# Feed-forward part of a post-norm layer: tile 2 loaded and measured among the last scores, subtractions on GpSimd, another order of stages

### What does this kernel compute?

```python
# x (2, 8192, 1024) f32; 16 heads of 64
q, k, v = rope(x @ Wq + bq), rope(x @ Wk + bk), x @ Wv + bv
ctx = softmax(q k^T / 8) v
x1 = layernorm(x + ctx)
prev = x1 shifted down by one row, zeros first
xr = mu_r * x1 + (1 - mu_r) * prev
xk = mu_k * x1 + (1 - mu_k) * prev
r = sigmoid(xr @ W_r.T)
y = r * (square(relu(xk @ W_k.T)) @ W_v.T)
out = layernorm(x1 + y)
```

### What does the change do?

- Tile 2's context is loaded in four pieces and its x rows through five buffers instead of three while the last 64 chunks of scores run; GpSimd adds and VectorE measures three of the four pieces there, the fourth at the block's start.
- The inputs of R and K are made as x1 shifted difference times mu plus the previous row: GpSimd subtracts once for both R and K (`tail_dx`), VectorE mixes (`mix`); ScalarE's `scaled` is gone.
- Tile 2's normalisation and the draining of its transposes go from ScalarE to VectorE.
- T2 is put ahead of O0, T3 ahead of R2, and the orders of ScalarE and VectorE follow; the output's means of odd and even tiles have memory of their own.

```diff
--- before
+++ after
+    late_at = {max(NCH - 64 + 16 * i + 18, done["fT", 15] + 3 + i): i for i in range(4)}
...
+                    sp.wait_ge(n_add, 8)
+                    if k > 0:
+                        sp.wait_ge(n_out[k - 1], 32)
+                sp.dma_start(out=nb[k % 5], in_=x_own_d[(8 + k) * 128:(9 + k) * 128, :]
+                             ).then_inc(xs_in[k % 5], 16)
+
+            def load_late(i):
+
+                sp.wait_ge(s_done, NCH - 64 + 16 * i + 16)
+                sp.wait_ge(cx_out[0], 16 * (NQU // 2))
+                sp.dma_start(out=x1_2[:, i * D:(i + 1) * D],
+                             in_=ctx_sp[(8 + i) * 128:(9 + i) * 128, :]
+                             ).then_inc(cs2_in[i], 16)
 
...
+                if g in late_at:
+                    load_late(late_at[g])
+                    load_xs(late_at[g])
+                    if late_at[g] == 3:
+                        load_xs(4)
...
+            def late_add(i):
+                pool.wait_ge(xs_in[i], 16)
+                pool.wait_ge(cs2_in[i], 16)
+                ap = x1_2[:, i * D:(i + 1) * D]
+                pool.tensor_tensor(ap, nb[i], ap, ALU.add).then_inc(f_add, 1)
...
+                if late_at.get(g - 10, 3) < 3:
+                    late_add(late_at[g - 10])
...
+            def late_stats(i):
+                dve.wait_ge(f_add, i + 1)
...
+                dve.drain()
+                dve.tensor_scalar(mv[:, 2 * i:2 * i + 1], mv[:, 2 * i:2 * i + 1], -1.0,
+                                  None, ALU.mult).then_inc(f_mv, 1)
 
...
+                if late_at.get(g - 15, 3) < 3:
+                    late_stats(late_at[g - 15])
...
-    ORDER = [("R", 0), ("K", 1), ("O", 0), ("T", 2), ("R", 1), ("O", 1), ("R", 2),
-             ("K", 2), ("T", 3), ("O", 2), ("R", 3), ("K", 3), ("O", 3)]
+    ORDER = [("R", 0), ("K", 1), ("T", 2), ("O", 0), ("R", 1), ("O", 1), ("T", 3),
+             ("R", 2), ("K", 2), ("O", 2), ("R", 3), ("K", 3), ("O", 3)]
...
             def load_xs(k):
-                if k >= 3:
-                    sp.wait_ge(f_add, k - 2)
-                m = 8 + k
-                sp.dma_start(out=nb[k % 3], in_=x_own_d[m * 128:(m + 1) * 128, :]
-                             ).then_inc(xs_in[k % 3], 16)
+                sp.wait_ge(f_add, k - 4)
+                sp.dma_start(out=nb[k % 5], in_=x_own_d[(8 + k) * 128:(9 + k) * 128, :]
+                             ).then_inc(xs_in[k % 5], 16)
...
                 sp.wait_ge(n_out[b], 32)
-            sp.wait_ge(g_mm, use["fT", 15] + 1)
...
                 load_xs(k)
-            sp.wait_ge(s_done, NCH)
-            sp.wait_ge(cx_out[0], 16 * (NQU // 2))
-            load_ctx(2)
             sp.wait_ge(g_ev, NUSE)
             sp.wait_ge(v_done, NQU)
+            sp.wait_ge(cx_out[1], 16 * (NQU // 2))
+            sp.dma_start(out=x1[3].rearrange("p (s d) -> p s d", s=4),
+                         in_=ctx_sp[3 * 512:4 * 512, :]
+                         .rearrange("(s p) d -> p s d", p=128)).then_inc(cg_in, 16)
             load_x1(0)
-            sp.wait_ge(cx_out[1], 16 * (NQU // 2))
...
-            for k in range(3, 8):
-                load_xs(k)
...
         def _(act):
-            def normalise(j):
+            def root(j):
                 act.wait_ge(f_mv, 4 * (j - 2) + 4)
                 act.activation(lnv, mv2[:, :, 1], AF.Ln, bias=epsv_sb[:, 0:1], scale=1.0)
                 act.drain()
-                act.activation(rstd, lnv, AF.Exp, bias=0.0, scale=-0.5)
+                act.activation(rstd, lnv, AF.Exp, bias=0.0, scale=-0.5).then_inc(f_root, 1)
...
 
             def x1T_out(j):
-                if j == 3:
-                    act.wait_ge(f_xk, 1)
-                else:
...
-                mu = mur_sb if TMP[i][0] == "r" else muk_sb
-                act.drain()
-                for cc in range(NCC):
-                    m = 8 * i + cc
-                    if m >= 2:
-                        act.wait_ge(f_tmpf, m - 1)
-                    act.activation(dx[m % 2], x1T3[:, cc, 1:513], AF.Identity, bias=0.0,
-                                   scale=mu[:, cc:cc + 1]).then_inc(f_tmp, 1)
...
+            root(2)
             act.wait_ge(g_ev, NUSE)
-            scaled(0)
             gate_out(0)
             hidden_out(1)
-            normalise(2)
-            x1T_out(2)
-            scaled(1)
-            scaled(2)
             gate_out(1)
+            root(3)
+            normalise(3)
             out_norm(0, 0, 4)
+            x1T_out(3)
             gate_out(2)
+            hidden_out(2)
             out_norm(1, 0, 4)
-            normalise(3)
-            hidden_out(2)
-            x1T_out(3)
-            scaled(3)
-            scaled(4)
             gate_out(3)
+            hidden_out(3)
             out_norm(2, 0, 4)
-            hidden_out(3)
             for s in range(4):
                 out_norm(3, s, 1)
...
-            for k in range(8):
+            def add_x(k):
                 j, s = 2 + k // 4, k % 4
-                pool.wait_ge(xs_in[k % 3], 16 * (k // 3 + 1))
-                if s == 0:
-                    pool.wait_ge(cg_in[j - 2], 16)
+                pool.wait_ge(xs_in[k % 5], 16 * (k // 5 + 1))
+                if k == 3:
+                    pool.wait_ge(cs2_in[3], 16)
+                elif k == 4:
+                    pool.wait_ge(cg_in, 16)
                 ap = x1[j][:, s * D:(s + 1) * D]
-                pool.tensor_tensor(ap, nb[k % 3], ap, ALU.add).then_inc(f_add, 1)
+                pool.tensor_tensor(ap, nb[k % 5], ap, ALU.add).then_inc(f_add, 1)
+
+            def tail_dx(j):
+                if j > 1:
+                    pool.wait_ge(t_col, j - 1)
+                for cc in range(NCC):
+                    m = 8 * (j - 1) + cc
+                    if m >= 2:
+                        pool.wait_ge(t_dxf, m - 1)
+                    pool.tensor_tensor(dx[m % 2], x1T3[:, cc, 1:513], x1T3[:, cc, 0:512],
+                                       ALU.subtract).then_inc(t_dx, 1)
+
+            add_x(3)
+            pool.wait_ge(f_mix, 2)
+            tail_dx(1)
+            for k in range(4, 8):
+                add_x(k)
+            tail_dx(2)
+            tail_dx(3)
 
         @blkf.vector
         def _(dve):
-            def stats(j):
+            def stats(j, s):
+                m = 4 * (j - 2) + s
+                ap = x1[j][:, s * D:(s + 1) * D]
+                dve.wait_ge(f_add, m + 1)
...
+                                  None, ALU.mult).then_inc(f_mv, 1)
+
+            def normalise_2():
+                dve.wait_ge(f_root, 1)
+                dve.drain()
+                dve.tensor_tensor(nmr, mv2[:, :, 0], rstd, ALU.mult)
+                dve.drain()
                 for s in range(4):
-                    m = 4 * (j - 2) + s
-                    ap = x1[j][:, s * D:(s + 1) * D]
-                    dve.wait_ge(f_add, m + 1)
-                    if m == 4:
-                        dve.wait_ge(f_ln, 4)
-                    dve.bn_stats(st6[:, 0:6], ap[:, 0:512])
-                    dve.bn_stats(st6[:, 6:12], ap[:, 512:1024])
-                    dve.drain()
-                    dve.bn_aggr(mv[:, 2 * s:2 * s + 2], st6)
-                    dve.drain()
-                    dve.tensor_scalar(mv[:, 2 * s:2 * s + 1], mv[:, 2 * s:2 * s + 1], -1.0,
-                                      None, ALU.mult).then_inc(f_mv, 1)
-
-            def mix(i):
-                kind, j = TMP[i]
-                dst, om, signal = ((xr, omr_sb, f_xr), (xk, omk_sb, f_xk))[kind == "k"]
+                    ap = x1[2][:, s * D:(s + 1) * D]
+                    dve.tensor_scalar(ap, ap, rstd[:, s:s + 1], nmr[:, s:s + 1],
+                                      ALU.mult, ALU.add).then_inc(f_ln, 1)
+
+            def x1T_out_2():
+                dve.drain()
+                for m in range(8):
+                    s, half = m // 2, m % 2
+                    dve.wait_ge(f_tr, m + 1)
+                    dve.tensor_copy(x1T3[:, half * 4:half * 4 + 4,
+                                         1 + s * 128:129 + s * 128],
+                                    ps_t[half][:, :].rearrange("p (c n) -> p c n", c=4)
+                                    ).then_inc(f_te, 1)
+
+            def mix(j):
+
                 for cc in range(NCC):
-                    m = 8 * i + cc
-                    dve.wait_ge(f_tmp, m + 1)
-                    dve.scalar_tensor_tensor(
-                        dst[j][:, cc * 512:(cc + 1) * 512], x1T3[:, cc, 0:512],
-                        om[:, cc:cc + 1], dx[m % 2], ALU.mult, ALU.add).then_inc(f_tmpf, 1)
-                dve.drain().then_inc(signal, 1)
+                    m = 8 * (j - 1) + cc
+                    dve.wait_ge(t_dx, m + 1)
+                    r = dve.scalar_tensor_tensor(
+                        xr[j][:, cc * 512:(cc + 1) * 512], dx[m % 2],
+                        mur_sb[:, cc:cc + 1], x1T3[:, cc, 0:512], ALU.mult, ALU.add)
+                    if j > 1:
```

(136 more changed lines are left out.)

### What does the profiler show before the change?

The page is one execution under the profiler, slowest core; times in us unless marked ns, Lnnn a source line. Parts: engine busy times, 40 slices in busy tenths (PEclk is TensorE's granted clock), DMA queues, the critical chain, the costliest instruction groups (busy, mean ns, idle before and its releaser), DMA issues. The chain is left out here.

```text
span 2550.8 us, 74315 instructions; the slowest of 8 cores (2527.5 to 2550.8 us)
## 1 busy us (share of the span) xinstructions
PE 2319.1 (91%) x28696; PEld 1085.5 (43%) x28696; DVE 1031.8 (40%) x2231; ACT 2301.9 (90%) x2301; POOL 244.0 (10%) x255
## 2 busy tenths in 40 slices
PE   3779998999999999999999999999999887888787
PEld 2434444444444444444444444444444433333332
DVE  3544333443253334443343434433443214533644
ACT  3459999999999999999999999999999999994564
POOL 1111110100010001000010001000100002212000
PEclk9989999999999999999999999999999999997778
DMA  9976771223213231233122222331132053305001
GB/s 272 317 168 153 171 187 60 89 89 116 72 68 106 95 98 50 96 119 100 48 88 101 93 64 84 109 109 47 68 109 89 18 93 105 104 6 202 33 34 67
DMA packets 69060, 261.30 MB, mean 102 GB/s; under 512 B 7668, under 2 KB 24180, under 8 KB 49910
## 3 DMA queue, kind: packets, MB, share of 16 engines
q1 hardware_dynamic: 64838, 227.19, 26.0%
q0 software_dynamic: 3888, 29.36, 6.8%
HBM read 248.13 MB, written 37.75 MB: 112 GB/s over the span
## 5 line engine op out<-in xcount | busy, mean ns | idle before, releaser
L845 ACT ACTIVATE pt<-ps_s,mhat 128x1024 bf16<-128x1024 f32 x2048 | 2110.7, 1114 | 35.4 <-PE ps_s L754 27.8
L754 PE MATMUL ps_s<-a,kT 64*64 64x512 bf16 x8192 | 839.4, 396 | 97.2 <-ACT pt L845 92.2
L773 PE MATMUL ps_x<-pt,v_sb 64*64 64x512 bf16 x4096 | 619.8, 377 | 3.3 <-issue 3.3
L773 PE MATMUL ps_y<-pt,v_sb 64*64 64x512 bf16 x4096 | 613.9, 377 | 1.1 <-issue 1.1
L754 PEld LDWEIGHTS ps_s<-a,kT 64*64 64x64 bf16 x8192 | 263.5, 103 | 723.5 <-issue 686.7
L544 PE MATMUL ps_g<-xt,a 128*128 128x512 bf16 x1024 | 272.1, 392 | 58.6 <-ACT xt L825 47.5
L877 POOL TENSOR_TENSOR a<-kT 128x512 bf16<-128x512 bf16 x128 | 132.8, 1038 | 1550.6 <-DVE kT L950 1550.6
L556 PE MATMUL ps_g<-a,xt 128*128 128x128 bf16 x4096 | 272.8, 221 | 7.7 <-DVE a L965 5.9
L773 PEld LDWEIGHTS ps_x<-pt,v_sb 64*64 64x64 bf16 x4096 | 232.4, 106 | 94.6 <-issue 4.6
L623 PE MATMUL ps_g<-pt,ones_sb 128*32 128x512 bf16 x4096 | 269.9, 384 | 0.6 <-ACT pt L845 0.6
L556 PEld LDWEIGHTS ps_g<-a,xt 128*128 128x128 bf16 x4096 | 232.2, 98 | 67.7 <-issue 66.5
(11 more groups left out here) (169 smaller groups left out, 1344.1 us busy)
## 6 DMA issues: line engine op xcount, KB each, us to landing
xt<-xT_spill SPq DMA_DIRECT2D x96, 1024.0 KB, 5.2
pt<-xT SPq DMA_DIRECT2D x16, 2048.0 KB, 15.7
a<-cs SPq DMA_DIRECT2D x128, 256.0 KB, 2.7
xt<-xT POOLq DMA_DIRECT2D x16, 1024.0 KB, 13.2
xT_spill<-xt SPq DMA_DIRECT2D x16, 1024.0 KB, 9.0
ctx_spill<-a SPq DMA_DIRECT2D x32, 256.0 KB, 2.5
a<-x_own SPq DMA_DIRECT2D x16, 512.0 KB, 5.4
a<-wqkv POOLq DMA_DIRECT2D x8, 768.0 KB, 10.7
```

Source lines behind the costliest of these rows:

```text
L754: r = pe.matmul(ps_s[n % 2][half * 64:half * 64 + 64, h * 512:(h + 1) * 512], kT[p % 2][h * 64:h * 64 + 64, c * 128 + half * 64:c * 128 + ...
L773: r = pe.matmul(acc[h * 64:h * 64 + 64, :], v_sb[p % 2][half * 64:half * 64 + 64, c * 128 + h * 64:c * 128 + h * 64 + 64], pt[half * 64:ha ...
L845: act.activation(pt[:, ppos(g) * 1024:(ppos(g) + 1) * 1024], ps_s[g % 2][:, :], AF.Exp, bias=mhat[:, g // WIN:g // WIN + 1], scale=0.125). ...
```

### How long did it take before?

| | |
|---|---|
| median of 3 runs (lowest to highest) | 2551.78 us (2550.63 to 2554.38) |
| profiled execution: its own time, span of the slowest core | 2552.43 us, 2550.8 us |
| busy: TensorE, ScalarE, VectorE, GpSimd | 2319.1, 2301.9, 1031.8, 244.0 us |
| first matmul of R0 on that core | 2310.62 us from the span's start |
| TensorE busy from 2310 to 2551 us | 190.2 us |

### What did the forecast say?

TensorE was taken to set the pace of the feed-forward part, though often standing: start 2310 + matmuls 179 + transposes 12 + idle 10 + drain 9 = 2520, plus 1 for time against span: 2521 us, range 2502 to 2537.

### Did it help?

The kernel now needs 1.8% less time.

| | before | after |
|---|---|---|
| runs compared, us | 2547.77 to 2554.38 | 2504.59, 2507.64 |
| ratio to before (95% interval) | | 0.9821 (0.9803 to 0.9839) |
| slowest core's span in the profiled execution, us | 2550.8 | 2503.1 |
| medians of the 8 cores: last score matmul to R0, us | 9.6 | 12.8 |
| from R0's first matmul to the core's end, us | 233.9 | 185.6 |

Two of the four runs after the change fell into disturbed executions (a lower granted clock on one or both dies) and are left out. 0.9821 of 2551.2 is 2505.5: the kernel is 45.7 us faster. Over the cores the feed-forward part is 48.3 us shorter and starts 3.2 us later after the last score, together 45.1.

A forecast was written before the change was run, and what follows sets the result against it.

The forecast's parts named there:

- the stops fall from 26.5 us in the named groups to about 10 in all: Feed-forward part: TensorE's idle time, 26.5 us in the groups named alone, falls to 10 us, mostly in O1.
- GpSimd's f32 work slows VectorE beside it, by a few us: Feed-forward part: a smaller risk that GpSimd's f32 work slows VectorE beside it, put at a few us.
- the matmuls run at a clock of 0.81, so that with the transposes they take 191 us: Feed-forward part: 672 matmuls at 0.267 us each take 179 us at clock 0.81; 64 transposes take 12 us.
- start at 2310: Start of the feed-forward part: its first gate matmul begins at about 2310 us.
- 9 us of drain at the end: End of the kernel: the drain after the last matmul, about 9 us, stays.
- Delays of this kind: Last scores: a smaller risk that extra adds and statistics delay VectorE's evictions, put at a few us.
- The way to the other side: Feed-forward part: denser work is granted clock 0.67, matmuls take 217 us, time 2559 us; slower was given 0.03.

### Why was the prediction right, and where one term was off?

**The main cause.** The change made the kernel faster because TensorE no longer stands behind the serial programs of VectorE and ScalarE in the feed-forward part. Its idle time between the first and the last matmul of that part fell from 48 to 13 us (medians of the 8 cores) and its busy time, at a higher granted clock (0.95 against 0.88), from 173 to 159 us. The part is 48.3 us shorter, and the kernel 45.7 us faster (2551.2 to about 2505.5 us, ratio 0.9821, 0.9803 to 0.9839).

**Which piece gave it.** No piece alone. With only the order of the stages undone, the part took 202.4 us against 185.6; with only the scalings back on ScalarE, 200.3; with both undone, 212.5; with only the early load of tile 2 undone, 191.5; the kernel before took 233.9. So the new order and the work taken from ScalarE are worth 26.9 us together once tile 2 comes early. Taken singly they are worth 16.8 and 14.7 us, 31.5 in all, so most of the two gains adds up. The early load together with VectorE's normalisation and drains is worth 21.4 us in the old order; the early load alone is worth 5.9 in the new one, where T2 waits 4.2 to 6.0 us for it. These two are not the same piece: VectorE's normalisation and drains of tile 2 were not tried apart from the rest, so how the 21.4 us divide is not shown.

**Predicted: the stops fall from 26.5 us in the named groups to about 10 in all.** Nearly so: 12.5 and 9.1 us ahead of the second product and the gate went to 0.0, and 13.5 us in all are left on the slowest core. The largest is 8.4 us in O1, where it was expected: VectorE does tile 3's statistics and mix 2 ahead of draining O1.

```profile
2377.56 10.52 PE L1441 MATMUL ps_m<-xt 128*128 128x512 bf16 x48
2396.47 5.10 PE L1441 MATMUL ps_m<-xt 128*128 128x512 bf16 x16 [8.39 <-DVE a L1661]
```

This is TensorE of the changed kernel in order of time: after 48 matmuls, six banks, it stands 8.39 us for the first drain.

**Predicted as a smaller risk: GpSimd's f32 work slows VectorE beside it, by a few us.** It did, and it makes up much of what is left. These are mixes of mix 2 on VectorE of the same core, the first before a subtraction of GpSimd that runs from 2381.43 to 2382.85 us, the last beside it:

```profile
2380.54 0.74 DVE L1629 SCALAR_TENSOR_TENSOR a<-bvb_sb,muk_sb,a 128x512 bf16<-128x512 f32 x1
2381.20 0.74 DVE L1625 SCALAR_TENSOR_TENSOR a<-bvb_sb,mur_sb,a 128x512 bf16<-128x512 f32 x1
2381.87 1.53 DVE L1629 SCALAR_TENSOR_TENSOR a<-bvb_sb,muk_sb,a 128x512 bf16<-128x512 f32 x1
```

Six of the eight second mixes take 1.5 us instead of 0.74, about 4.7 us of the 8.4 that TensorE stands for mix 2. That is an estimate from these durations, and no run tried it: with ScalarE's scalings in place of the subtractions O1 stood 8.6 us, but there VectorE waited 2.90 us for ScalarE at the start of mix 2 and kept to ScalarE's pace. The normalisation ahead of T2 took 7.3 us beside GpSimd's adds against 3.0 with GpSimd idle, and T2 is where 4.0 us of the rest are.

**Predicted: the matmuls run at a clock of 0.81, so that with the transposes they take 191 us.** This step failed. TensorE was busy for 159 us on the slowest core, 32 us less, since it was granted 1.00 in most stretches of the part, 0.96 in the mean. The 0.81 was read from the slowest core alone. It held there, and on its neighbour, through stretches in which the other cores ran at or near 1.00. Core 3 of the kernel before, where the slowest core shows 0.76 in the first of these stretches and 30.00 us busy at 0.81 in the second:

```profile
2310.00:2340.00 30.00, 30.00 (x137) 13.42 (x135) 9.12 (x18) 12.60 (x21) 7.10 (x3) 0.98 0.98 330
2400.00:2430.00 30.00, 26.84 (x122) 11.27 (x121) 24.11 (x48) 11.60 (x20) 0.00 (x0) 1.00 0.17 67
```

So 0.81 did not come with dense matmuls as such: core 3 had no idle time in the first stretch and was granted 0.98. The other cores' rows, there before the change was made, would have shown it.

**Predicted: start at 2310, 9 us of drain at the end.** Too little by 7 and 4 us. R0 began at 2317.55 on the slowest core. Of that, 3.2 us (median of the cores) lie between the last score and R0. The statistics of tile 2's third piece (1.9 us of VectorE) stand ahead of the last softmax sum, and the two groups of matmuls behind that longer stop ran at a clock of 0.50 instead of 1.00 on core 3, 2.93 us instead of 1.65. Delays of this kind were named as a smaller risk of a few us, and put at nothing in the sum. With the loads, adds and statistics back behind the scores the gap was 10.1 us instead of 12.8. The rest of the 7 us lies ahead of the last score, which came 3.7 us later on this core and 0.7 us earlier in the median of the cores; its cause is open. The drain was 12.9 us, and it had been 12.6 before, so the 9 us were misread.

**Luck in the total.** The sum for the span was 2520 us; 2520 - 32 + 7 + 4 + 4 = 2503 us, the span measured, with the last 4 us for the idle time. The time forecast was 16 us too high because one large term was too high and three small ones too low, and half of the large error was made good by the small ones.

**The way to the other side: a clock of 0.67 throughout, 2559 us.** It did not come: the denser part was granted more, a mean of 0.96 on the slowest core.

**Was it the clock that gained?** Not as a cause of its own in the old arrangement. With matmuls that no one reads put where TensorE stood, the kernel before was granted 0.95 to 0.97 in the part and took 232.6 us for it against 233.9, a ratio of 0.9985 (0.9972 to 0.9999). TensorE had slack there, so faster matmuls mostly became longer waits: in the kernel before, the slowest core, at 0.81 in long stretches, was busy 190 us and idle 37, and core 3, never at 0.81, busy 173 and idle 50, with 240 and 236 us for the part. After the change TensorE sets the pace, and a matmul costs 0.216 us; there the clock counts. With ScalarE's scalings put back, two cores were granted 0.81 for their last matmuls, about 50 us, and the others 1.00: the part took 204 us on the two and 199 to 201 on the others. How much of the 14 us less busy time belongs to the clock alone and how much to slowed matmuls that used to hide waits was not separated.

### What carries over to other kernels?

Where TensorE stands although no engine is full, follow the programs of the draining engines in order: what stands ahead of a drain that frees banks is on the critical path, and moving the producers of the next stage ahead of the drains (transposes before the product, one subtraction for two inputs) can give tens of us. Undo each piece alone and also together: here the order (16.8 us) and the scalings (14.7 us) gave 26.9 together, and only the joint run showed that they mostly add up. Read a granted clock from all cores before it goes into a sum, and expect it to count only once TensorE is the bottleneck.

### What did the runs show of the hardware that was not expected?

- Besides half and full clock there was a steady level of 0.81 (between the two levels of 1.2 and 2.4 GHz): on cores 0 and 1 of the kernel before, over 2400 to 2430 us with TensorE full, where each 128x512 bf16 matmul lasted 435 to 438 ns against 379 at 1.00 and followed the last by 0.2625 us against 0.216. It came back to 1.00 only about 2480, among stops and starts. The Trainium skill, TensorE: Matmul & The Clock Gate, Part 1, names such a level beside half and full clock: a peak-current limit that takes a whole die to 13/16 (81.2 %) once three of its cores run dense matmuls. The level agrees. That it takes the whole die does not: cores 2 and 3 of the same die were granted 0.98 and 1.00 from 2400 to 2430. Nor did the level come in the changed kernel, where all eight cores were busy 28.95 to 30.00 us of each 30 from 2400 to 2460 at 1.00.
- A stop of 8.4 us cost more than itself. TensorE's clock was 1.00 before it, 0.77 in 2390 to 2395, within the stop, and 0.55 in 2395 to 2400, in which it started again, then 1.00. The 16 matmuls behind the stop took 5.10 us, against 3.6 at 0.216 us each.
- GpSimd's f32 work and VectorE's slow each other: the mixes took 749 ns with GpSimd idle and 1007 and 1328 ns in the mean in the kernel with GpSimd's subtractions, the normalisation of 1024 columns 808 and 1882 ns (beside its adds), the subtraction itself 1032 ns at best and 1414 in the median. By the Trainium skill, SBUF — State Buffer, section Who interferes with whom, a VectorE instruction with two inputs in SBUF contends with a GpSimd instruction that reads SBUF, and `tensor_scalar` can also enter a mode that does; the durations agree. The mixes have two inputs in SBUF.
